# Routing weights applied to each expert's output by VectorE instead of to its activations by GpSimd

## The chip, the cores and the metric

The program runs on the eight cores of one Trainium2 chip. Each core works alone on half of one batch's sequence: 1,024 tokens of 256 features. The metric is the device time of the slowest core in microseconds. Names of engines: TensorE (PE in the profile, its weight loads PEld), VectorE (DVE), ScalarE (ACT), GpSimd (POOL), SyncE (SP).

## What is computed

A transformer layer: two branches of attention with a feed-forward part, a layer norm, then a mixture of experts and a last layer norm. The change touches the mixture alone. With `xf` the normalised tokens:

```
cw = (one_hot(topk_idx, E) * topk_w[..., None]).sum(1)      # 4 of 16 experts a token, weights sum to 2.5
act = silu(einsum('nh,eih->nei', xf, Wg)) * einsum('nh,eih->nei', xf, Wu)
y = einsum('nei,ne,ehi->nh', act, cw, Wd)                    # every expert, weighted by cw
shared = silu(xf @ Ws_g.T) * (xf @ Ws_u.T) @ Ws_d.T
x = layernorm(x + (x + y + shared))
```

All 16 experts are computed for every token; a token's weight is zero for the 12 that it doesn't use. The shared expert has twice an expert's width and is handled as two units without a weight.

## The kernel before

After attention a core has its tokens in two chunks of 512 (`CHUNKS`). The rest runs in three periods, -1, 0 and 1, each a loop over slots `u` from 0 to 25 on every engine. Slots 0 to 7 are the feed-forward units of the next chunk, slots 8 to 25 the 18 expert units of the present one (`NF` = 8, `UNITS` = 26, `SHARED` = 2). Period -1 holds feed-forward units only, period 0 ("the first period" of experts) both, period 1 ("the second") experts only. While period 0 computes the experts of chunk 0, it also normalises chunk 1 and routes it, at the slots that `SLOT` lists.

Precision is kept by splitting every operand into a rounded high part and the remainder, so a product is three matmuls (`exact`, L1084 to L1086). One expert unit goes through these steps:

- TensorE, `up`: 12 matmuls of 512 columns into `p_unit`, one of two buffers; gate and up features of 128 rows by 512 tokens.
- ScalarE: silu of the gate half into `gated` (L1291).
- GpSimd, for the 16 routed experts: `gated` times the weights (L1668). They are wanted as one row along the tokens, copied to all 128 partitions. For that TensorE turns the token-wise weights `cw` (L1100), VectorE copies them out (L1558), SyncE stores them to DRAM and loads each expert's row back to all partitions, 32 loads of 256 KB (L1059) into two buffers.
- VectorE, `product`: the up half of `p_unit` times `gated` (L1379).
- ScalarE, `high_part`: the rounded product, `act_hi` (L1276).
- VectorE, `low_part`: the remainder, `act_lo` (L1387).
- TensorE, `down`: 12 matmuls of 256 columns into `p_acc`, the only such buffer, where all 18 units of a chunk are summed.

No engine has a planner. Each has its own instructions in a fixed order, written out in its `period`, and waits on counting semaphores. On TensorE a slot holds `up(u)` and then `down(u - 2)` (`LAG`). On VectorE a slot holds `low_part(u - 1)`, `product(u)`, the low weights and the normalising and routing steps. On ScalarE the order within a slot, cut to the experts, is

```
for u in range(UNITS):                                        # L1279
    act.wait_ge(up_done, P.unit(u) + 1)
    act.wait_ge(operand, P.unit(u) - 1)
    nc.scalar.activation(gated[side], p_unit[side][:, 0, :], ACT.Silu)   # L1291
    if u - 1 >= NF and u - 1 in P.units:
        high_part(P, u - 1)          # waits for product(u - 1), writes act_hi, L1276
```

In period 0 the low parts of the expert weights are made by VectorE, one unit a slot (`low_weights`, L1563), four slots ahead. After the last unit of a chunk VectorE adds twice the residual to `p_acc` in `fin` (`add_final`, L1569; for the last chunk in two halves, L1602), takes its statistics, GpSimd the inverse root, and SyncE stores it. In period 1 the routed experts come first and the two shared units last.

## Time and profile before

| | |
|---|---|
| median of 3 runs | 664.67 us (661.0 to 666.29) |
| the profiled execution | 666.08 us, span 664.3 us on the slowest core (core 0) |
| spans of the eight cores | 650.2 to 664.3 us |
| busy on core 0 | PE 610.4, DVE 493.1, ACT 384.2, POOL 168.5 us |
| the experts on core 0 | first period from 478.8, second from 576.1 to 655 us |
| TensorE's granted clock, mean of core 0 | 0.976 |

A profile is one execution, recorded on the slowest core. Times in a timeline count from the start of the span: start, duration (us), engine, line, operation, output <- input, partitions x elements, count, and in brackets how long the engine stood idle before and which instruction ended that. A row of stretches has the stretch, its length, then for PE, PEld, DVE, ACT and POOL the busy time with the number of instructions, the granted clock of TensorE as a share of 2.4 GHz (PEclk), the busy share of the DMA engines and what they moved; an engine without work in it can be missing.

### The profile page before, as it was taken

What the parts mean: (1) busy time and instruction counts of PE and PEld (TensorE: products, weight loads), DVE (VectorE), ACT (ScalarE), POOL (GpSimd) and SP (SyncE); (2) the same over time, 40 slices, a digit from 0 to 9 for tenths busy, and PEclk for the clock granted to TensorE, in tenths of its full rate; (3) what the DMA queues carried; (4) which work ended last, traced back from release to release, by engine and by line L of the source; (5) the groups of instructions that cost most, each with busy time, mean ns of one, the idle gap of its engine ahead of it and who ended that gap; (6) DMA issues with size and microseconds to landing.
All of it is one profiled execution on the core that took longest, in us unless ns stands there. A gap on an engine that the chain in (4) does not pass through costs nothing. (4 is left out here: it accounts for less than half of the span.)

```text
span 664.3 us, 10051 instructions; the slowest of 8 cores (650.2 to 664.3 us)
## 1 busy us (share of the span) xinstructions
PE 610.4 (92%) x3634; PEld 335.4 (50%) x3634; DVE 493.1 (74%) x665; ACT 384.2 (58%) x727; POOL 168.5 (25%) x208
## 2 busy tenths in 40 slices
PE   8997999999989999999999998899897898999994
PEld 4452333333323333333333332488776786888883
DVE  5568888877888988988978885368876869554444
ACT  3017887777777877878868878577531242222221
POOL 4994101121394430000000001222003523333220
PEclk9689999999999999999999999999897999999998
DMA  7545110000243321100000000291013122334321
GB/s 200 149 126 129 41 35 0 1 2 1 48 130 98 109 64 42 26 1 0 1 2 1 1 1 1 70 325 66 1 14 99 42 56 54 59 65 94 64 34 33
DMA packets 39753, 38.01 MB, mean 57 GB/s; under 512 B 24198, under 2 KB 28312, under 8 KB 39672
## 3 DMA queue, kind: packets, MB, share of 16 engines
q1 hardware_dynamic: 35544, 28.17, 18.2%
q0 software_dynamic: 4016, 9.19, 4.8%
q8 instruction: 30, 0.49, 0.3%
q14 instruction: 19, 0.16, 0.1%
q10 hardware_dynamic: 144, 0.00, 0.0%
HBM read 23.51 MB, written 1.11 MB: 37 GB/s over the span
## 5 line engine op out<-in xcount | busy, mean ns | idle before, releaser
L613 DVE TENSOR_REDUCE max_part<-p_pair 128x1 f32<-128x1024 f32 x256 | 305.4, 1221 | 57.9 <-PE p_pair L339 56.5
L590 ACT ACTIVATE prob<-p_score 128x512 f32<-128x512 f32 x512 | 270.8, 603 | 77.3 <-PE p_score L356 77.3
L339 PE MATMUL p_pair<-k_rows,q_rows 63*128 63x512 f32 x512 | 198.2, 467 | 18.4 <-ACT prob L590 5.2
L356 PE MATMUL p_score<-q_rows,k_rows 64*128 64x512 f32 x512 | 199.8, 464 | 2.8 <-ACT prob L590 2.8
L339 PEld LDWEIGHTS p_pair<-k_rows,q_rows 63*128 63x128 f32 x512 | 83.3, 187 | 192.1 <-ACT prob L590 143.1
L373 PE MATMUL p_av<-prob,v_ones 128*32 128x512 f32 x1024 | 136.4, 604 | 2.4 <-ACT prob L590 0.7
L356 PEld LDWEIGHTS p_score<-q_rows,k_rows 64*128 64x128 f32 x512 | 82.5, 184 | 12.8 <-ACT prob L590 12.5
L1387 DVE TENSOR_TENSOR act_lo<-gated,act_hi 128x512 fp32r<-128x512 f32 x52 | 48.3, 928 | 47.8 <-ACT act_hi L1276 47.6
L1291 ACT ACTIVATE gated<-p_unit 128x512 f32<-128x512 f32 x36 | 21.6, 599 | 106.2 <-PE p_unit L1086 83.8
L1668 POOL TENSOR_TENSOR gated<-gated,cw_all 128x512 f32<-128x512 f32 x32 | 43.9, 1376 | 112.6 <-ACT gated L1291 70.3
L1084 PE MATMUL p_unit<-h_feat,w_experts_high 128*128 128x512 f32 x144 | 58.2, 404 | 7.0 <-DVE gated L1379 7.0
L1085 PE MATMUL p_unit<-h_feat,w_experts_high 128*128 128x512 f32 x144 | 57.8, 401 | 0.0
L1086 PE MATMUL p_unit<-h_feat,w_experts_low 128*128 128x512 f32 x144 | 57.8, 401 | 0.0
L221 POOL DMA_DIRECT2D q_rows<-y_feat x96 | 46.0, 486 | 32.4 <-PE p_score L356 21.3
L1084 PE MATMUL p_acc<-w_experts_high,act_hi 128*128 128x256 f32 x144 | 41.5, 288 | 5.2 <-DVE act_lo L1387 5.1
L1276 ACT ACTIVATE act_hi<-gated 128x512 fp32r<-128x512 f32 x52 | 32.7, 628 | 22.9 <-DVE gated L1379 15.0
L830 POOL TENSOR_TENSOR z_scale<-z_var_eps,z_power 128x8 f32<-128x8 f32 x1 | 1.7, 1667 | 159.6 <-DVE z_var_eps L682 159.6
L1086 PE MATMUL p_acc<-w_experts_high,act_lo 128*128 128x256 f32 x144 | 40.6, 282 | 0.0
L1085 PE MATMUL p_acc<-w_experts_low,act_hi 128*128 128x256 f32 x144 | 40.5, 281 | 0.0
L373 PEld LDWEIGHTS p_av<-prob,v_ones 128*32 128x32 f32 x1024 | 20.8, 108 | 35.6 <-issue 19.5
L1379 DVE TENSOR_TENSOR gated<-p_unit,gated 128x512 f32<-128x512 f32 x36 | 24.6, 682 | 16.9 <-POOL gated L1668 16.8
L1084 PEld LDWEIGHTS p_unit<-h_feat,w_experts_high 128*128 128x128 f32 x144 | 27.6, 192 | 12.6 <-DVE gated L1379 7.7
(193 smaller groups left out, 704.2 us busy)
## 6 DMA issues: line engine op xcount, KB each, us to landing
cw_all<-cw_kept SPq DMA_DIRECT2D x32, 256.0 KB, 4.8
w_raw<-in_experts SPq DMA_DIRECT2D x17, 384.0 KB, 13.2
k_rows<-k_part SPq DMA_DIRECT2D x96, 64.0 KB, 2.1
q_rows<-y_feat POOLq DMA_DIRECT2D x96, 64.0 KB, 2.6
q_rows<-max_neg SPq DMA_DIRECT2D x128, 0.5 KB, 2.0
ff_raw<-in_ff POOLq DMA_DIRECT2D x8, 256.0 KB, 4.1
x_feat<-in_x_feat SPq DMA_DIRECT2D x4, 256.0 KB, 5.7
x_in<-in_x_own SPq DMA_DIRECT2D x2, 512.0 KB, 7.2
```

The source lines that it names most:

```text
L221: queue.dma_start(qs[SIDE * half + j:SIDE * (half + 1):ROW_STEP, h, :].bitcast(F32), q_part[part][h:DH:H, :].bitcast(F32)).then_inc(done, 16)
L339: done = nc.tensor.matmul(banks[:, side, :], qs[row:row + MAX_ROW, h, q0:q0 + T], ks[row:row + MAX_ROW, h, kc * C:(kc + 1) * C], start=Tru ...
L356: nc.tensor.matmul(bank[:, :], ks[row:row + SIDE, h, key:key + T], qs[row:row + SIDE, h, c * C:(c + 1) * C], start=True, stop=True).then_i ...
L373: last = nc.tensor.matmul(p_av[32 * j:32 * j + 2 * DK, :], va[branch][:, col:col + 2 * DK], prob[quad % 2][:, j, :], start=(quad == 0), st ...
L590: nc.scalar.activation(prob[k // QUAD % 2][:, k % QUAD, :], bank[:, :], ACT.Exp, scale=1.0 / DK ** 0.5).then_inc(act_read, 1)
L613: nc.vector.reduce_max(mpart[n % 2][:, t, kc:kc + 1], pair, AX.X).then_inc(dve_read, 1)
L1084: nc.tensor.matmul(dst, lhs[0], rhs[0], start=start, stop=False)
L1085: nc.tensor.matmul(dst, lhs[0], rhs[1], start=False, stop=False)
L1086: return nc.tensor.matmul(dst, lhs[1], rhs[0], start=False, stop=stop)
L1276: nc.scalar.activation(act_hi[side][:, :], gated[side][:, :], ACT.Copy).then_inc(high_made, 1)
L1387: nc.vector.tensor_tensor(act_lo[side][:, :], gated[side][:, :], act_hi[side][:, :].bitcast(F32), ALU.subtract).then_inc(operand, 1)
L1668: nc.gpsimd.tensor_tensor(gated[side][:, :], gated[side][:, :], cwb[:, n % CW_BUFS, :], ALU.mult).then_inc(weighted, 1)
```

## The change

The weights are no longer multiplied into the activations. Each routed expert's down products are now a group of their own in `p_acc`: the first of its matmuls starts the buffer afresh. When the group is done, VectorE takes it out, in four instructions of 128 tokens by 256 features: `z = p_acc * cw + z`, with the weight as a scalar of each partition, since in `p_acc` the tokens lie on the partitions. The two shared units form one group, taken as `z = 2 z + p_acc` in two instructions. TensorE waits for the take of the group before (`taken`) ahead of each group's first matmul. VectorE's take of unit `u - 3` (`TAKE_LAG`) stands in slot `u` between `low_part(u - 1)` and `product(u)`. The turning of the weights, their way through DRAM, the row buffers and GpSimd's multiplication are gone, as is the final addition; the statistics of the last norm read `z` itself, and begin at slot 10 instead of 9. In both periods the shared units come first. GpSimd makes the low parts of the last eight units' weights, one in each of the slots 10 to 17 of period 0, each after `up_done` of that slot. ScalarE's program is as it was. Cut to its core:

```diff
-CW_BUFS = 2
+GROUPS = E + 1
+LOW_BY_DVE = 10
...
-SLOT = dict(f_add=8, f_stats=9, f_scale=9, f_norm=11,
...
+SLOT = dict(f_stats=10, f_scale=10, f_norm=12,
...
-TURNS = [("h", 0), ("h", 1), ("gate", 0), ("cw", 0)]
-FIRST_TURNS = [("first_h", 0), ("first_h", 1), ("first_gate", 0), ("first_cw", 0)]
+TURNS = [("h", 0), ("h", 1), ("gate", 0)]
+FIRST_TURNS = [("first_h", 0), ("first_h", 1), ("first_gate", 0)]
...
+TAKE_LAG = LAG + 1
...
-        e = u - NF
-        return e if self.i + 1 < CHUNKS else (e + SHARED) % NX
+        return u - NF
+    def group(self, u):
+        return self.i * GROUPS + max(self.expert(u) - SHARED + 1, 0)
...
-            def keep_weights(c):
-                sp.dma_start(cw_kept[c, :, :], cw_rows[rows_of(c), :]).then_inc(cw_stored, 16)
-                sp.wait_ge(cw_stored, 16 * (c + 1))
...
-                    sp.wait_ge(ring_read, P.ring("first_cw") + 1)
-                    keep_weights(0)
-                for r in range(E if P.experts else 0):
-                    n = P.i * E + r
-                    if n >= CW_BUFS:
-                        sp.wait_ge(weighted, n - CW_BUFS + 1)
-                    rows = cw_kept[P.i, r:r + 1, :].broadcast_to([128, C])
-                    sp.dma_start(cwb[:, n % CW_BUFS, :], rows).then_inc(cw_loaded[n % CW_BUFS], 16)
-                    if P.i == 0 and r == CW_BUFS - 1:
-                        load_x(1)
-                    if r == 6 and P.prev:
-                        store(P.num(-1))
-                if P.routes:
-                    sp.wait_ge(ring_read, P.ring("cw") + 1)
-                    keep_weights(P.num(1))
+                    sp.wait_ge(cw_ready, 1)
+                    load_x(1)
...
-                    if P.i == 0:
+                    if P.i == 0 and e < LOW_BY_DVE:
                         pe.wait_ge(lo_made, e + 1)
+                    elif P.i == 0:
+                        pe.wait_ge(lo_made_late, e + 1 - LOW_BY_DVE)
                     for i in range(2):
...
-                if u == NF:
-                    if P.next:
-                        pe.wait_ge(r_added, P.num(2))
-                    else:
-                        pe.wait_ge(f_added, P.num())
+                if u == NF and P.next:
+                    pe.wait_ge(r_added, P.num(2))
+                if u >= NF and P.expert(u) != SHARED - 1 and P.group(u):
+                    pe.wait_ge(taken, P.group(u))
+                first = u in (0, NF) or u >= NF + SHARED
+                done = u == NF - 1 or u >= NF + SHARED - 1
                 ws, col = (w2, u * D) if u < NF else (wx, x_col(P.expert(u), 2))
...
-                                 [w_[:, col:col + D] for w_ in ws], u in (0, NF) and t % 2 == 0,
-                                 u in (NF - 1, UNITS - 1) and t % 2 == 1)
+                                 [w_[:, col:col + D] for w_ in ws], first and t % 2 == 0, done and t % 2 == 1)
...
-                if P.expert(u) >= SHARED:
-                    dve.wait_ge(weighted, P.i * E + P.expert(u) - SHARED + 1)
-                else:
-                    dve.wait_ge(silu_done, P.i * NX + u - NF + 1)
+                dve.wait_ge(silu_done, P.i * NX + u - NF + 1)
...
-                if P.prev and u == SLOT["f_add"]:
-                    add_final(P)
                 if P.prev and u == SLOT["f_stats"]:
-                    dve.wait_ge(f_added, P.num())
-                    statistics("f", tiles(fin))
+                    dve.wait_ge(taken, P.i * GROUPS)
+                    statistics("f", tiles(z_of(P.i - 1)))
                 if P.prev and u == SLOT["f_norm"]:
-                    normalise("f", tiles(fin), P.num(-1)).then_inc(f_ready, 1)
+                    normalise("f", tiles(z_of(P.i - 1)), P.num(-1)).then_inc(f_ready, 1)
                 c = P.num(1)
...
+            def take_group(P, u, tiles=range(TC)):
+                e, z = P.expert(u), z_of(P.i)
+                if e < SHARED:
+                    for t in tiles[::2]:
+                        last = nc.vector.scalar_tensor_tensor(out=z[:, t:t + 2, :], in0=z[:, t:t + 2, :], scalar=2.0,
+                                                              in1=p_acc[:, t:t + 2, :], op0=ALU.mult, op1=ALU.add)
+                else:
+                    dve.wait_ge(cw_ready, P.i + 1)
+                    dve.wait_ge(taken, P.group(u))
+                    for t in tiles:
+                        last = nc.vector.scalar_tensor_tensor(out=z[:, t, :], in0=p_acc[:, t, :],
+                                                              scalar=cw[P.i][:, t, e - SHARED:e - SHARED + 1],
+                                                              in1=z[:, t, :], op0=ALU.mult, op1=ALU.add)
+                return last
+            def take_behind(P, u):
+                e = P.expert(u) - TAKE_LAG
+                if e < 0 and not P.prev:
+                    return
+                if e < 0:
+                    P, e = Period(P.i - 1), e + NX
+                if e == SHARED - 2:
+                    return
+                dve.wait_ge(down_done, P.unit(NF + e) + 1)
+                take_group(P, NF + e).then_inc(taken, 1)
...
                     if u in P.units and u >= NF:
+                        take_behind(P, u)
                         product(P, u)
-                    if P.i == 0 and 0 <= u + LOW_AHEAD - NF < NX:
+                    if P.i == 0 and 0 <= u + LOW_AHEAD - NF < LOW_BY_DVE:
                         low_weights(u + LOW_AHEAD - NF)
...
-            dve.wait_ge(f_stored, 16 * (CHUNKS - 1))
+            P = Period(CHUNKS - 1)
+            for u in range(UNITS, UNITS + TAKE_LAG - 1):
+                take_behind(P, u)
             for half, (done, n) in enumerate(((half_done, 1), (down_done, units_before(CHUNKS)))):
                 dve.wait_ge(done, n)
                 ts = slice(half * TC // 2, (half + 1) * TC // 2)
-                nc.vector.scalar_tensor_tensor(out=fin[:, ts, :], in0=z_of(CHUNKS - 1)[:, ts, :], scalar=2.0,
-                                               in1=p_acc[:, ts, :], op0=ALU.mult, op1=ALU.add).then_inc(f_added, 1)
-                dve.wait_ge(f_added, CHUNKS + half)
-                statistics("f", tiles(fin)[ts], half * TC // 2)
+                take_group(P, UNITS - 1, range(TC)[ts]).then_inc(f_added, 1)
+                dve.wait_ge(f_added, half + 1)
+                statistics("f", tiles(z_of(P.i))[ts], half * TC // 2)
...
-                    if u in P.units and u >= NF and P.expert(u) >= SHARED:
-                        r, side = P.expert(u) - SHARED, P.side(u)
-                        pool.wait_ge(silu_done, P.i * NX + u - NF + 1)
-                        n = P.i * E + r
-                        pool.wait_ge(cw_loaded[n % CW_BUFS], 16 * (n // CW_BUFS + 1))
-                        nc.gpsimd.tensor_tensor(gated[side][:, :], gated[side][:, :], cwb[:, n % CW_BUFS, :], ALU.mult
-                                                ).then_inc(weighted, 1)
+                    e = u - NF + LOW_BY_DVE - 2
+                    if P.i == 0 and LOW_BY_DVE <= e < NX:
+                        pool.wait_ge(up_done, P.unit(u) + 1)
+                        pool.wait_ge(hi_made, 2 * (e + 1))
+                        nc.gpsimd.tensor_tensor(w_low[:, cols_of[e]], w_raw[:, cols_of[e]], wx[0][:, cols_of[e]].bitcast(F32),
+                                                ALU.subtract).then_inc(lo_made_late, 1)
```

## Rows read from the trace of the kernel before

**Rows 1.** Stretches of core 0: the experts' first and second period.
```profile
core 0: us, PE busy (x) PEld busy (x) DVE busy (x) ACT busy (x) POOL busy (x), PEclk, DMA share, GB/s
478.80:576.10 97.30, 85.42 (x474) 72.20 (x473) 73.35 (x129) 29.53 (x50) 27.83 (x19) 0.96 0.24 52
576.10:647.50 71.40, 71.40 (x410) 62.46 (x409) 34.78 (x49) 19.22 (x34) 22.80 (x18) 1.00 0.33 65
```

**Rows 2.** Timeline of core 0: the last round of the second period, and the end.
```profile
647.53 0.39 PE L1084 MATMUL p_unit<-h_feat,w_experts_high 128*128 128x512 f32 x1
...
650.31 0.28 PE L1084 MATMUL p_acc<-w_experts_high,act_hi 128*128 128x256 f32 x1
...
650.51 0.60 ACT L1291 ACTIVATE gated<-p_unit 128x512 f32<-128x512 f32 x1 [3.08 <-PE p_unit L1086]
651.00 0.62 ACT L1276 ACTIVATE act_hi<-gated 128x512 fp32r<-128x512 f32 x1
...
651.66 0.69 DVE L1387 TENSOR_TENSOR act_lo<-gated,act_hi 128x512 fp32r<-128x512 f32 x1 [2.91 <-ACT act_hi L1276]
652.27 0.68 DVE L1379 TENSOR_TENSOR gated<-p_unit,gated 128x512 f32<-128x512 f32 x1
653.65 0.69 DVE L1387 TENSOR_TENSOR act_lo<-gated,act_hi 128x512 fp32r<-128x512 f32 x1 [0.70 <-ACT act_hi L1276]
...
654.39 0.39 PE L1084 MATMUL p_acc<-w_experts_high,act_hi 128*128 128x256 f32 x1 [0.30 <-DVE act_lo L1387]
...
655.48 0.69 DVE L1602 SCALAR_TENSOR_TENSOR x_in<-z_tok,p_acc 128x512 f32<-128x512 f32 x1 [1.14 <-PE p_acc L1086]
```

**Rows 3.** Stretches of core 0, p_turn alone: TensorE turns tokens; products of the gate.
```profile
533.57:534.36 0.79, 0.79 (x8) 0.79 (x8) 0.00 (x0) 0.16 (x1) 1.00 0.00 0
538.65:541.24 2.59, 2.59 (x24) 2.59 (x24) 0.00 (x0) 0.00 (x0) 1.00 0.16 36
```

**Rows 4.** Timelines: first weights on core 0; TensorE's pauses on cores 0, 3, 4, 2, 7.
```profile
500.77 2.49 POOL L1668 TENSOR_TENSOR gated<-gated,cw_all 128x512 f32<-128x512 f32 x2 [34.44 <-DMA cw_all<-cw_kept]
...
502.88 0.80 PE L1084 MATMUL p_unit<-h_feat,w_experts_high 128*128 128x512 f32 x1 [5.74 <-DVE gated L1379]
...
494.82 0.80 PE L1084 MATMUL p_unit<-h_feat,w_experts_high 128*128 128x512 f32 x1 [3.90 <-DVE gated L1379]
...
494.54 0.50 PE L1084 MATMUL p_unit<-h_feat,w_experts_high 128*128 128x512 f32 x1 [3.90 <-DVE gated L1379]
...
491.19 0.50 PE L1084 MATMUL p_unit<-h_feat,w_experts_high 128*128 128x512 f32 x1 [2.17 <-DVE gated L1379]
...
493.20 0.50 PE L1084 MATMUL p_unit<-h_feat,w_experts_high 128*128 128x512 f32 x1 [2.41 <-DVE gated L1379]
```

**Rows 5.** Stretches of 6 us after these pauses, cores 0, 3, 4, 2, 7.
```profile
502.88:508.88 6.00, 6.00 (x16) 4.89 (x17) 5.93 (x16) 1.08 (x2) 1.10 (x2) 0.50 0.28 89
...
494.82:500.82 6.00, 6.00 (x20) 4.94 (x21) 5.93 (x16) 1.26 (x3) 1.10 (x2) 0.59 0.33 89
...
494.54:500.54 6.00, 6.00 (x25) 5.07 (x26) 5.93 (x16) 1.73 (x3) 1.10 (x2) 0.72 0.38 89
...
491.19:497.19 6.00, 6.00 (x25) 5.05 (x26) 5.93 (x14) 1.73 (x3) 1.67 (x2) 0.72 0.38 122
...
493.20:499.20 6.00, 6.00 (x32) 5.19 (x33) 5.93 (x15) 1.73 (x3) 1.10 (x2) 1.00 0.31 89
```

**Rows 6.** Timeline of VectorE, core 0: scalar_tensor_tensor of 128x256.
```profile
507.99 1.67 DVE L1352 SCALAR_TENSOR_TENSOR z_tok<-z_tok,r_mean_var,affine 128x256 f32<-128x256 f32 x4
```

**Rows 7.** Timeline of TensorE, core 0: down products after a wait, and the next up.
```profile
553.99 0.39 PE L1084 MATMUL p_acc<-w_experts_high,act_hi 128*128 128x256 f32 x1 [1.32 <-DVE act_lo L1387]
...
555.53 0.39 PE L1084 MATMUL p_unit<-h_feat,w_experts_high 128*128 128x512 f32 x1
```

**Rows 8.** Timelines of core 0: GpSimd beside VectorE's remainder.
```profile
513.59 1.29 POOL L1668 TENSOR_TENSOR gated<-gated,cw_all 128x512 f32<-128x512 f32 x1 [2.79 <-ACT gated L1291]
...
514.07 1.37 DVE L1387 TENSOR_TENSOR act_lo<-gated,act_hi 128x512 fp32r<-128x512 f32 x1 [1.24 <-ACT act_hi L1276]
```

More of the change, by code:

```diff
@@ L971, in experts @@
         gated = [sb(f"gated{i}", [128, C]) for i in range(2)]
-        cwb = sb("cw_all", [128, CW_BUFS, C])
-        cw_kept = nc.dram_tensor("cw_kept", (CHUNKS, E, C), F32, kind="Internal").ap()
         NORMS = "zrsf"
@@ L991, in experts @@
         wsum = sb("w_sum", [T, TC])
-        cw = sb("cw_tok", [T, TC, E])
-        cw_rows = sb("cw_rows", [32 * (OCH - 1) + E, C])
-        rows_of = lambda c: slice(32 * c, 32 * c + E)
+        cw = [sb(f"cw_tok{c}", [T, TC, E]) for c in range(OCH)]
         ecmp = [x[:, k * C:(k + 1) * C].bitcast(BF16).rearrange("p (t i j) -> p t i j", t=TC, i=E) for k in range(2)]
@@ L1035, in store @@
                 sp.wait_ge(f_ready, c + 1)
-                sp.dma_start(out[row:row + C, :].rearrange("(t p) f -> p t f", p=T), fin[:, :, :]
+                sp.dma_start(out[row:row + C, :].rearrange("(t p) f -> p t f", p=T), z_of(c)
                              ).then_inc(f_stored, 16)
-            def keep_weights(c):
-                sp.dma_start(cw_kept[c, :, :], cw_rows[rows_of(c), :]).then_inc(cw_stored, 16)
-                sp.wait_ge(cw_stored, 16 * (c + 1))
             load_x(0)
@@ L1074, in _ @@
                 sp.dma_start(out[row:row + C // 2, :].rearrange("(t p) f -> p t f", p=T),
[L1075 removed]
+                             z_of(CHUNKS - 1)[:, half * tiles:(half + 1) * tiles, :]).then_inc(f_stored, 16)
             sp.wait_ge(f_stored, 16 * (CHUNKS + 1))
@@ L1093, in bank_of @@
                 return p_ring[P.bank(job, j)]
-            def turn_weights(P, job, c):
-                pe.wait_ge(cw_ready, c + 1)
-                bank = bank_of(P, job)
-                for t in range(TC):
-                    last = nc.tensor.transpose(bank[0:E, t * T:(t + 1) * T], cw[:, t, :], ident[:, :])
-                last.then_inc(ring_full, 1)
             def turn_tokens(P, job, src):
@@ L1564, in low_weights @@
                                         ALU.subtract).then_inc(lo_made, 1)
-            def add_final(P):
-                dve.wait_ge(down_done, units_before(P.i))
-                nc.vector.scalar_tensor_tensor(out=fin, in0=z_of(P.i - 1), scalar=2.0, in1=p_acc[:, :, :],
-                                               op0=ALU.mult, op1=ALU.add).then_inc(f_added, 1)
             def period(P):
```

34 lines of the change are left out of this document (12 added, 22 removed).

## The prediction

> **What bounds the kernel now.** I read the stage of the experts first, as stretches of core 0. In the second period (the last chunk's 18 experts) TensorE is busy for all of its 71.40 us, at full clock, and VectorE for 34.78: 17 rounds of 4.20 us, each the up products of one expert (2.78, from p_unit to p_acc) and the down products of an earlier one. The first period takes 97.30 us for 18 rounds; 18 x 4.20 and two transposing jobs that stay as they are (0.79 + 2.59 = 3.4) make 79.0, so 18.3 us are lost there [rows 1, 2, 3]. The largest piece is one wait of 5.74 us, while GpSimd stands 34.44 us for the first weight row sent through DRAM; after it TensorE ran 6 us at a granted 0.50 [rows 4, 5]. The change takes that wait away.
>
> Then I read the order within one round, in the last one of the second period [rows 2]. The up products of u begin at 647.53. ScalarE takes silu(u) at 650.51, as soon as they end, and only then, at 651.00, the rounding of expert u-1 (act_hi), which stands behind silu(u) in its program. VectorE's remainder of u-1 (act_lo) follows at 651.66, 4.13 us after the round began, and the product of u after that. Today this lateness costs nothing: TensorE needs the remainder of u-1 only a round later.
>
> **The change, part by part.** Units are numbered as in the code; 8 to 25 are the experts of a period.
>
> *The new wait.* p_acc is one buffer, and every group now starts it afresh, so the down products of u-2 wait until VectorE has taken u-3. On TensorE they stand in slot u right behind the up products of u. VectorE's take of u-3 stands in slot u too, but behind the remainder of u-1, which waits for act_hi of u-1, which waits behind silu(u), which waits for the up products of u. So a ring closes: up(u), silu(u), act_hi(u-1), act_lo(u-1), take(u-3), down(u-2), up(u+1). Everything behind the waiting down products on TensorE, the next up products first, waits too, and ScalarE and VectorE after those. VectorE's free time doesn't help, since it waits in order.
>
> The length of a ring, from the start of up(u):
> - 4.13 to the start of act_lo(u-1), and 0.61 until VectorE's next instruction starts (651.66 to 652.27) [rows 2].
> - The take is four scalar_tensor_tensor of 128x256. No row has this form reading PSUM. Four of them from SBUF took 1.67; one of 128x512 from PSUM took 0.69 with a constant in the scalar's place, so four half as long lie between 2 x 0.69 = 1.4 and 4 x 0.69 = 2.8. I take 1.67, the same size and the same kind of scalar [rows 2, 6].
> - 0.05 from VectorE's end to TensorE's start (653.65 + 0.69 to 654.39), and 1.54 for down products that start after a wait until the next up (553.99 to 555.53) [rows 2, 7].
>
> Sum 8.00 us instead of 4.20. TensorE stands for 6.46 - 2.98 = 3.5 us of each. The two other products of VectorE, its low weights and the routing of the next chunk lie in what VectorE has left (8.0 - 0.61 - 1.67 - 0.68 = 5.0 a ring), so I cost them at nothing; were the ring short, they would be the cover that is gone.
>
> *How many rings.* First period: slots 12 to 25, so 14 (the down products of 8 and 9 wait for no take). Second: the first slot has its take ready early, since the remainder before it waits for no new up products, and the shared expert in slot 11 has no take: 18 slots less 2, of which the last runs into the end, so 15 rings and two rounds of 4.20 before the last up products. With the last one, 30 pauses.
>
> *GpSimd's low weights.* Eight subtractions of 128x768, one a slot from 10 to 17, beginning when silu begins. A 128x512 of GpSimd took 1.29, so about 1.9; act_lo beside it took 1.37 instead of 0.69, being held to its end [rows 2, 8]. So act_lo, wanted 1.15 after silu starts, is held about 0.8 in slots 12 to 17: 6 x 0.8 = 4.8; bounds 0 and, if the bias addition on GpSimd gets in ahead once more, about 8. They are needed eight slots later, so nobody waits for them, and on VectorE they save only free time.
>
> *What goes.* The weights' turn, copy, two stores to DRAM and 32 loads on SP, GpSimd's multiplications, and the final addition leave; SP keeps the second load of x behind the weights' semaphore, five slots before its reader. Of all this the 5.74 lies on the path, with the slow stretch behind it. The first chunk's statistics move two slots later on an idle stretch of VectorE, and its store ends long before the kernel does.
>
> *The end.* Only the last two takes and down products follow the last up products, but now in turn. From up(25): take(22) ends at 6.4; product, act_hi and act_lo of 25 take 2.07 (652.27 to 654.34), to 8.4; take(23) to 10.1; down(24) 1.7, take(24) 1.7, to 13.5; the first half of down(25) is ready 1.09 after its start (654.39 to 655.48), at 14.6. From there to the end of the span 664.3 - 655.48 = 8.8, and 0.3 for four small takes in place of two larger: 23.7, against 664.3 - 647.53 = 16.8 now [rows 2].
>
> **The sum.** up(12) starts at 502.88 - 5.74 = 497.1. First period: 14 x 8.0 = 112.0, less 0.4 for the shared take (two of 0.69), plus 4.8 and 3.4: 616.9. Second: 15 x 8.0 + 2 x 4.2 = 128.4: 745.3. End 23.7: **769.0 us at full clock**.
>
> *The clock.* Here the trace has only bounds. After pauses of TensorE of 2.41 and 2.17 us the six us that followed had a granted clock of 1.00 and 0.72, after two of 3.90 us 0.59 and 0.72, after 5.74 us 0.50: losses of 0, 1.7, 2.5, 1.7 and 3.0 us, by (1 - clock) x 6, a fall to 1.2 GHz for part of the time [rows 4, 5]. For 3.5 us I take 1.5, the middle between the two pairs (0.85 and 2.1); the straight line gives 1.8, but those losses are summed over 6 us of unbroken work, and a ring has 4.5. 30 x 1.5 = 45: **span 814**. The profiled execution took 666.08 for a span of 664.3, and the median of the runs is 1.4 below it: 814 + 1.8 - 1.4, about **815 us**, 150 more than now.
>
> **The rivals.**
> 1. *Every pause costs 3.0*, as the one of 5.74 did: 769 + 90 = 859. Against it: the nearest rows are 1.7 and 2.5. This is also what the Trainium skill states ("TensorE: Matmul & The Clock Gate", section "HAM oscillation — how this bites in real kernels"): a kernel whose short bursts of matmuls alternate with waits can be throttled again at every wait, so that each burst starts slow. The trace bears it out for both pauses of 3.90, and for one of the two shorter ones.
> 2. *The clock holds*, as after the pause of 2.41: 769 us. For it: work returns every 8 us.
> 3. *The ring doesn't close, and the time is not slower.* Place: VectorE's take in slot u. If it ends before up(u) does (2.78 us after it starts), TensorE goes on at 4.20 a round. Then 5.74 + 3.0 come back, and up to the whole 18.3, less the 6.9 of the longer end: 653 to 663. For it: VectorE is busy only half of the second period. Against it: all rows of act_hi there stand behind silu [rows 2], and the change leaves ScalarE's order alone.
> 4. *A short wait only*: were act_hi(u-1) done before silu(u), the take would end at about 3 us and cost some 0.5 a round, 30 x 0.5 = 15 over rival 3's upper end: about 675.
>
> **Numbers.** Forecast 0.72, rival 1 0.10, rival 2 0.08, rival 3 0.08, rival 4 0.02. The range reaches from rival 2 (769) to 2.5 lost at every pause (769 + 75, 845); with what the forecast loses at its edges it leaves out about 2 in 10. One per cent, 6.6 us, is about what a measurement of this kernel can tell from no change. Rival 3 is split: faster 0.04, within 0.04; slower 0.92.
>
> **What would show it.** In the changed trace the p_acc matmuls that begin a group should wait about 3.5 us, about 30 times, for VectorE's scalar_tensor_tensor on z_tok; act_lo should stand right before that take and act_hi right behind silu; rounds of 8 us or more in both periods; four takes of about 1.67; a granted clock well under 1.00 from slot 12 on; act_lo held behind GpSimd in six slots; and no wait of 5.7 for the first weights. It is wrong if rounds of 4.2 us go on in the second period: then the take is reached earlier than ScalarE's order says. If rounds are near 8.0 but the total isn't, the clock's term is the one that was mis-sized.

## The result, and the profile after

The changed kernel takes **826.69 us** (median of 4 runs, 822.79 to 839.0) against 663.0 us (661.0 to 666.29) for the kernel before on the same chip: 1.2443 times as long [1.2358, 1.2528]. The forecast was 815 us, its range 769 to 845. The profiled execution of the changed kernel took 826.77 us, with a span of 825.0 on core 2; the other cores lie between 811.6 and 822.7. In some runs some of the cores are held at a lower granted clock than the others and the time is longer; the ratios leave such runs out, which keeps one of the four runs of e3 below (the other three took 846 to 850 us) and gives e10, where two cores or more had a mean granted clock under 0.94 in each of its six runs, no ratio at all.

First the stretches of core 2, cut where those of the kernel before were: first period of the experts, second period, end (columns as there).

```profile
core 2: us, PE busy (x) PEld busy (x) DVE busy (x) ACT busy (x) POOL busy (x), PEclk, DMA share, GB/s
483.30:648.80 165.50, 106.41 (x467) 89.71 (x466) 84.16 (x173) 28.98 (x50) 19.65 (x11) 0.82 0.01 4
648.80:797.80 149.00, 95.49 (x410) 78.76 (x410) 49.91 (x109) 19.07 (x34) 1.01 (x1) 0.83 0.01 4
797.80:825.00 27.20, 11.35 (x49) 9.44 (x48) 12.18 (x33) 1.74 (x3) 1.49 (x2) 0.69 0.06 20
```

Against [rows 1] the first period grew from 97.3 to 165.5 us, the second from 71.4 to 149.0. TensorE, busy without a gap in the second period before, now stands for 53.5 of 149 us, and its granted clock over the stretch is 0.83 instead of 1.00. VectorE works 49.9 us instead of 34.8, still only a third of the time: no engine is full, so it is worth looking for a chain.

The waits from 483.30 to 825 name it (engine, line waited for: us in total, times, longest us).

```profile
ACT gated L1264 <- PE p_unit L1067: 246.7, 34, 11.6
DVE act_lo L1355 <- ACT act_hi L1249: 176.2, 34, 7.6
PE p_acc L1065 <- DVE z_tok L1535: 108.6, 30, 4.2
PE p_acc L1065 <- DVE z_tok L1527: 10.0, 2, 6.8
PE p_acc L1065 <- DVE act_lo L1355: 2.6, 1, 2.6
```

TensorE waits for the take (L1535, and L1527 for the shared group), VectorE for act_hi, ScalarE for the up products: each for the next, once around. One turn of this ring at full clock, from the timeline of core 2:

```profile
638.38 0.35 PE L1065 MATMUL p_acc<-w_experts_high,act_hi 128*128 128x256 f32 x1 [3.59 <-DVE z_tok L1535]
...
639.87 0.39 PE L1065 MATMUL p_unit<-h_feat,w_experts_high 128*128 128x512 f32 x1
...
642.85 0.60 ACT L1264 ACTIVATE gated<-p_unit 128x512 f32<-128x512 f32 x1 [6.91 <-PE p_unit L1067]
643.34 0.62 ACT L1249 ACTIVATE act_hi<-gated 128x512 fp32r<-128x512 f32 x1
644.00 0.69 DVE L1355 TENSOR_TENSOR act_lo<-gated,act_hi 128x512 fp32r<-128x512 f32 x1 [5.17 <-ACT act_hi L1249]
644.60 1.66 DVE L1535 SCALAR_TENSOR_TENSOR z_tok<-p_acc,cw_tok,z_tok 128x256 f32<-128x256 f32 x4
646.17 0.68 DVE L1347 TENSOR_TENSOR gated<-p_unit,gated 128x512 f32<-128x512 f32 x1
646.40 0.35 PE L1065 MATMUL p_acc<-w_experts_high,act_hi 128*128 128x256 f32 x1 [3.59 <-DVE z_tok L1535]
```

From one group's first matmul to the next are 8.02 us, where [rows 2] had rounds of 4.20. act_lo starts 4.13 after the up products (639.87 to 644.00), to the hundredth what it was before. The take follows right behind it, and TensorE starts 0.14 after the take. The product (L1347) plays no part; its operands were ready 2.7 us earlier, but it stands behind the take in VectorE's program.

What a pause costs in clock is seen in the starts of the groups in the second period, all behind a pause of the same length (timeline of TensorE, core 2):

```profile
740.75 0.36 PE L1065 MATMUL p_acc<-w_experts_high,act_hi 128*128 128x256 f32 x1 [3.59 <-DVE z_tok L1535]
748.78 0.36 PE L1065 MATMUL p_acc<-w_experts_high,act_hi 128*128 128x256 f32 x1 [3.59 <-DVE z_tok L1535]
758.36 0.36 PE L1065 MATMUL p_acc<-w_experts_high,act_hi 128*128 128x256 f32 x1 [3.59 <-DVE z_tok L1535]
767.94 0.55 PE L1065 MATMUL p_acc<-w_experts_high,act_hi 128*128 128x256 f32 x1 [3.59 <-DVE z_tok L1535]
778.33 0.36 PE L1065 MATMUL p_acc<-w_experts_high,act_hi 128*128 128x256 f32 x1 [3.59 <-DVE z_tok L1535]
```

The turns last 8.03, 9.58, 9.58 and 10.39 us, and this sequence repeats from 703 to 806. The stretches of these four turns show that the difference goes with the granted clock (the column behind POOL):

```profile
740.75:748.78 8.03, 4.44 (x24) 3.59 (x25) 2.85 (x7) 1.12 (x2) 0.00 (x0) 1.00 0.00 0
748.78:758.36 9.58, 5.98 (x25) 4.98 (x25) 2.87 (x7) 1.11 (x2) 0.00 (x0) 0.82 0.00 0
758.36:767.94 9.58, 5.99 (x24) 4.82 (x25) 2.85 (x7) 1.12 (x2) 0.00 (x0) 0.74 0.00 0
767.94:778.33 10.39, 6.79 (x25) 5.66 (x25) 2.87 (x7) 1.11 (x2) 0.00 (x0) 0.75 0.01 2
```

TensorE is busy 4.44 us of the first turn and 5.98 to 6.79 of the others, with the same pause ahead of each. Over the ring's 8.02 a pause costs 0, 1.6, 1.6 and 2.4 us, 1.4 in the mean.

The first period also holds two stalls that the forecast did not have (timeline of core 2, slots 10 to 12):

```profile
494.71 1.80 POOL L1652 TENSOR_TENSOR w_experts_low<-w_raw,w_experts_high 128x768 fp32r<-128x768 f32 x1 [23.94 <-PE p_unit L1067]
494.86 1.71 DVE L1415 TENSOR_SCALAR cw_tok<-w_selected 128x64 f32<-128x64 f32 x1
...
497.22 0.58 PE L1065 MATMUL p_acc<-w_experts_high,act_hi 128*128 128x256 f32 x1 [2.59 <-DVE act_lo L1355]
...
506.83 1.39 DVE L1306 BATCH_NORM_STATS2 r_stats<-z_tok 128x6 f32<-128x256 f32 x4
...
508.75 1.67 DVE L1325 SCALAR_TENSOR_TENSOR z_tok<-z_tok,r_mean_var,affine 128x256 f32<-128x256 f32 x4
...
510.45 2.17 DVE L1355 TENSOR_TENSOR act_lo<-gated,act_hi 128x512 fp32r<-128x512 f32 x1
512.54 1.27 DVE L1527 SCALAR_TENSOR_TENSOR z_tok<-z_tok,p_acc 128x512 f32<-128x512 f32 x2
...
513.96 0.55 PE L1065 MATMUL p_acc<-w_experts_high,act_hi 128*128 128x256 f32 x1 [6.80 <-DVE z_tok L1527]
```

cw_tok, an instruction on 128x64 that takes 0.20 us by itself, lasts nearly as long as GpSimd's low weights beside it; act_lo stands behind it, and TensorE waits 2.59 us. In slot 12 the statistics and r_norm of the next chunk, and an act_lo held to 2.17 us, stand ahead of the first take: 6.80. The same take of the shared group in the second period, with none of these ahead of it, ends a pause of 3.22.

### The profile page after: what moved, and what is told of

It is laid out like the page before. It is cut to its first block and busy times, and to the rows that moved or that the text cites. A ratio compares the mean times of both kernels' runs of the same rounds, so it can differ in the third digit from the quotient of the medians.

```text
span 825.0 us, 10133 instructions; the slowest of 8 cores (811.6 to 825.0 us)
## 1 busy us (share of the span) xinstructions
PE 662.4 (80%) x3626; PEld 373.1 (45%) x3626; DVE 523.8 (63%) x784; ACT 383.3 (46%) x727; POOL 138.7 (17%) x184
## 5 line engine op out<-in xcount | busy, mean ns | idle before, releaser
L1355 DVE TENSOR_TENSOR act_lo<-gated,act_hi 128x512 fp32r<-128x512 f32 x52 | 41.8, 804 | 181.6 <-ACT act_hi L1249 181.3
L1065 PE MATMUL p_acc<-w_experts_high,act_hi 128*128 128x256 f32 x144 | 54.2, 377 | 121.2 <-DVE z_tok L1535 108.6
L1065 PEld LDWEIGHTS p_acc<-w_experts_high,act_hi 128*128 128x128 f32 x144 | 36.9, 256 | 134.9 <-issue 131.8
L1065 PE MATMUL p_unit<-h_feat,w_experts_high 128*128 128x512 f32 x144 | 66.7, 463 | 0.0
L1066 PE MATMUL p_unit<-h_feat,w_experts_high 128*128 128x512 f32 x144 | 65.2, 453 | 0.0
L1067 PE MATMUL p_unit<-h_feat,w_experts_low 128*128 128x512 f32 x144 | 64.3, 446 | 0.0
L1535 DVE SCALAR_TENSOR_TENSOR z_tok<-p_acc,cw_tok,z_tok 128x256 f32<-128x256 f32 x128 | 53.0, 475 | 4.6 <-PE p_acc L1067 4.6
L1067 PE MATMUL p_acc<-w_experts_high,act_lo 128*128 128x256 f32 x144 | 52.6, 365 | 0.0
L1066 PE MATMUL p_acc<-w_experts_low,act_hi 128*128 128x256 f32 x144 | 51.8, 360 | 0.0
L1249 ACT ACTIVATE act_hi<-gated 128x512 fp32r<-128x512 f32 x52 | 32.5, 626 | 19.0 <-PE p_acc L1067 18.3
L1067 PEld LDWEIGHTS p_acc<-w_experts_high,act_lo 128*128 128x128 f32 x144 | 39.1, 272 | 0.0
L1066 PEld LDWEIGHTS p_acc<-w_experts_low,act_hi 128*128 128x128 f32 x144 | 38.5, 268 | 0.1
```

Of the source, the lines that this page charges most:

```text
L1065: nc.tensor.matmul(dst, lhs[0], rhs[0], start=start, stop=False)
L1066: nc.tensor.matmul(dst, lhs[0], rhs[1], start=False, stop=False)
L1067: return nc.tensor.matmul(dst, lhs[1], rhs[0], start=False, stop=stop)
L1249: nc.scalar.activation(act_hi[side][:, :], gated[side][:, :], ACT.Copy).then_inc(high_made, 1)
L1355: nc.vector.tensor_tensor(act_lo[side][:, :], gated[side][:, :], act_hi[side][:, :].bitcast(F32), ALU.subtract).then_inc(operand, 1)
L1535: last = nc.vector.scalar_tensor_tensor(out=z[:, t, :], in0=p_acc[:, t, :], scalar=cw[P.i][:, t, e - SHARED:e - SHARED + 1], in1=z[:, t, : ...
```

## The experiments

My theory is the ring: ScalarE puts act_hi of unit u - 1 behind silu of u, VectorE puts the take behind that act_lo, and one accumulator makes TensorE wait for the take. The rivals are that the take is simply too much work or too slow, that starting p_acc afresh for every group costs TensorE its time, that GpSimd's new work holds VectorE, and that the clock accounts for more than the ring. The table gives for the slowest core of each profiled execution the length of the first period (from the start of up(8) to that of the next chunk's up(8)), the 17 rounds from there to up(25), and the rest of the span, read off the starts of the up products; the ratio is that of the timed runs against the kernel before on the same chip.

| kernel | first period | 17 rounds | from up(25) | ratio to before |
|---|---|---|---|---|
| before | 97.3 | 71.4 | 16.8 | 1 |
| changed | 165.5 | 149.0 | 27.2 | 1.2443 [1.2358, 1.2528] |
| e1, take first | 110.4 | 75.9 | 23.4 | 1.0430 [1.0371, 1.0488] |
| e2, act_hi first | 109.4 | 81.3 | 23.0 | 1.0552 [1.0519, 1.0586] |
| e12, both moves | 103.4 | 72.5 | 21.7 | 1.0171 [1.0100, 1.0241] |
| e3, pauses filled | 147.6 | 129.3 | 26.2 | (one run) |
| e4, no GpSimd low weights | 162.2 | 149.1 | 27.2 | 1.2344 [1.2257, 1.2432] |
| e5, e12 and steps spread | 99.6 | 72.5 | 21.4 | 1.0184 [1.0134, 1.0234] |
| e6, e12 and halves | 98.4 | 71.4 | 19.2 | 1.0101 [1.0073, 1.0128] |
| e7, all edits | 92.2 | 72.2 | 16.9 | 0.9983 [0.9938, 1.0028] |
| e8, e5 without GpSimd low weights | 99.1 | 72.5 | 22.4 | 1.0127 [1.0067, 1.0188] |
| e9, e7 without GpSimd low weights | 94.8 | 71.4 | 16.9 | 1.0064 [1.0023, 1.0104] |
| e11, e7 with these later | 93.4 | 71.4 | 17.0 | 0.9989 [0.9955, 1.0023] |

**The ring opened at one place, at the other, at both.** e1 moves the take ahead of act_lo in VectorE's program:

```
+    if u in P.units and u >= NF:
+        take_behind(P, u)
     if u - 1 >= NF and u - 1 in P.units:
         low_part(P, u - 1)
     if u in P.units and u >= NF:
-        take_behind(P, u)
         product(P, u)
```

> The changed kernel with one thing moved: on VectorE the take of unit u-3 stands ahead of the remainder (act_lo) of u-1 instead of behind it. Same instructions, same counts. Theory of the ring: the take no longer waits for silu(u) and act_hi(u-1), so it ends about 1.7 us into the up products of u and the pause of 3.6 us before each group is gone; what is left is a looser ring over two rounds, 4.13 + 0.61 + 0.65 + 1.67 + 0.05 + 1.54 = 8.65, or 4.3 us a round. Second period about 75 us from up(8) to up(25) instead of 149, clock back at 1.00 there, total 655 to 680 us. Rival (VectorE has too little time for 128 more instructions, wherever they stand; or the group-wise start of p_acc itself costs TensorE): the order changes little, 800 us or more.

e2 moves act_hi of u - 1 ahead of silu(u) in ScalarE's program, and leaves VectorE's order:

```
     for u in range(UNITS):
+        if u - 1 >= NF and u - 1 in P.units:
+            high_part(P, u - 1)
         if u in P.units:
...
-        if u - 1 >= NF and u - 1 in P.units:
-            high_part(P, u - 1)
```

> The changed kernel with one thing moved: on ScalarE the rounding (act_hi) of unit u-1 stands ahead of silu(u) instead of behind it. VectorE's order is that of the changed kernel. Theory of the ring: act_lo(u-1) and the take no longer wait for the up products of u; counted from the start of up(u-1) the take ends at 2.98 + 0.62 + 0.68 + 0.65 + 0.65 + 1.67 = 7.3, and the next but one up products start at 8.8: 4.4 us a round, about 0.1 above the other order. Total 660 to 690 us. Rival (VectorE short of time, or the group-wise start itself): 800 us or more. If this one breaks the ring and the move on VectorE doesn't, or the other way round, the ring was drawn wrongly.

e12 has both.

> Both moves together: on VectorE the take before the remainder, on ScalarE the rounding before silu. Theory of the ring: nothing of round u then stands ahead of the take, it ends at about 6.1 of the 7.0 us that TensorE gives it, and the second period runs at 4.20 us a round. Total 650 to 672 us, some 3 to 6 us less than with either move alone; the first period keeps waits in the slots where VectorE has 2 to 4 us of normalising or routing. Rival (VectorE short of time): like the changed kernel.

Each move alone takes away about four fifths of the loss: the ratio falls from 1.244 to 1.043 and 1.055, with as many takes of the same length and groups that still start afresh. So the rivals that the take is too much work and that the fresh start costs TensorE fall, and the order is shown to be the cause. In e2 one link of the ring is left, and the timeline of its second period shows what it is worth:

```profile
656.78 0.35 PE L1065 MATMUL p_acc<-w_experts_high,act_hi 128*128 128x256 f32 x1 [0.38 <-DVE z_tok L1535]
...
658.54 0.63 ACT L1249 ACTIVATE act_hi<-gated 128x512 fp32r<-128x512 f32 x1 [1.51 <-PE p_acc L1067]
659.20 0.69 DVE L1355 TENSOR_TENSOR act_lo<-gated,act_hi 128x512 fp32r<-128x512 f32 x1 [1.38 <-ACT act_hi L1249]
659.81 1.65 DVE L1535 SCALAR_TENSOR_TENSOR z_tok<-p_acc,cw_tok,z_tok 128x256 f32<-128x256 f32 x4
...
661.61 0.36 PE L1065 MATMUL p_acc<-w_experts_high,act_hi 128*128 128x256 f32 x1 [0.39 <-DVE z_tok L1535]
```

act_hi now waits for the end of the down products, as it must (they read its buffer), act_lo and the take follow, and a round is 4.83 us: a wait of 0.38, 0.63 us in all more than 4.20. The granted clock stays at 1.00 between 600 and 650. With both moves, the stretches of e12 (core 3, its slowest) are:

```profile
477.70:581.20 103.50, 87.61 (x467) 74.04 (x466) 84.60 (x181) 30.23 (x50) 20.55 (x11) 0.93 0.02 6
581.20:653.70 72.50, 71.88 (x411) 62.32 (x410) 51.16 (x110) 20.98 (x34) 1.38 (x1) 1.00 0.02 8
653.70:675.40 21.70, 8.87 (x50) 7.70 (x48) 12.40 (x34) 1.87 (x3) 1.48 (x2) 0.83 0.07 25
```

The second period is within 1.1 us of [rows 1], at full clock, with 16 us more of VectorE's work in it. All three came out slower than I had written: by the ratios and some 664 us for before they are 692, 700 and 675, that is 12, 10 and 3 us above the upper ends. I had counted the ring alone, and in e2 without act_hi's wait for the down products (4.4 us a round instead of 4.83); the waits that are left in e12 lie in slots 10, 12, 15 and 20 to 22 of the first period, and at the end.

**The clock.** e3 keeps the ring and puts 12 matmuls that nobody reads into each pause, on the other up buffer:

```
+def fill(P, u):
+    pe.wait_ge(product_made, P.i * NX + u - NF)
...
+            for _ in range(3):
+                nc.tensor.matmul(p_unit[other][:, i, :], wx[0][:, cols], hT[P.i % 2][0][:, k, :],
+                                 start=True, stop=True)
...
+    if P.experts and u in P.units and (u >= NF + 4 or P.prev and u in (NF + 1, NF + 2)):
+        fill(P, u)
```

> The changed kernel, with 12 matmuls of 512 columns more in each of its 30 pauses, written to the p_unit buffer that the next up products start afresh; they wait only for the product that has long read it, and take 12 x 0.233 = 2.8 of the pause's 3.6 us. Their results are never read. Theory (the pauses themselves are what brings the granted clock down): the rounds stay at 8.0 us as the ring is untouched, the clock in the second period goes from 0.8 to 1.00, and the total falls by what the clock had cost, 1.3 us a round or about 40 us, to some 787 us (775 to 800). Rival (the clock falls for another reason, such as the load itself): no gain, 820 us or more. If the prediction's 1.5 us a pause is right the gain is 45.

785.55 us, by the one run that counts. Its stretches (core 3):

```profile
478.00:640.00 162.00, 138.82 (x696) 115.39 (x696) 93.22 (x199) 31.97 (x55) 19.84 (x11) 0.96 0.01 4
640.00:740.00 100.00, 89.85 (x457) 73.77 (x455) 38.04 (x86) 14.55 (x26) 1.01 (x1) 1.00 0.02 6
```

A turn is 8.04 us there, as in the changed kernel at its best, so the ring does not depend on the clock; the clock is 1.00 between 640 and 740. Both periods and the end take 303.1 us instead of 341.7, so filling the pauses gave back 38.6 us, 1.3 for each of the 30. The 117.6 us by which 303.1 still exceeds the 185.5 of the kernel before are there at a granted clock of 0.96 and 1.00 in the two periods, so the rival by which the clock accounts for more than the ring falls; so does the one that it holds.

**GpSimd's low weights.** e4 gives all 18 back to VectorE (`LOW_BY_DVE = NX`).

> The changed kernel with all 18 low weights on VectorE again, as before the change; the moved routing weights stay. Ring theory (act_hi behind the next silu, the take behind act_lo, one accumulator): the ring stays at 8.02 us, and GpSimd's share gives back only what it lengthens: the pauses of 4.15 us in slots 13 to 17 go to 3.59 (5 x 0.56 = 2.8), cw_tok in slot 10 takes 0.20 instead of 1.71 (1.5), the pause of slot 12 shrinks by about 1, so 5 to 6 us: 821 (816 to 825), ratio about 1.235. Rival A, that GpSimd's instructions are a main cause (VectorE held while they run): under 790. Rival B, that VectorE has no room for the 8 low weights of 0.87 us that come back: 7 us slower, 830 to 836.

The waits of e4 (core 1), to be held against those of the changed kernel:

```profile
PE p_acc L1065 <- DVE z_tok L1535: 105.8, 30, 3.7
PE p_acc L1065 <- DVE z_tok L1527: 10.0, 2, 6.7
PE p_acc L1065 <- DVE act_lo L1355: 1.1, 1, 1.1
```

2.8 us less at L1535: five pauses fall from 4.15 to 3.59. And 1.5 less at act_lo, since cw_tok takes 0.20 again. The pause of slot 12 stays at 6.73, against what I wrote: now the bias that GpSimd adds to x holds the same act_lo, to 2.71 us. So GpSimd's part costs some 4 us of the 160 by the trace; the intervals of the two ratios overlap. VectorE's eight extra subtractions add no wait.

**What keeps e12 above the kernel before.** Three kernels on the same chip. e5 spreads VectorE's steps for the next chunk:

```
-    r_add=8, r_stats=11, r_scale=11, r_norm=11, r_shift=14, s_stats=14, s_scale=14, s_norm=15,
+    r_add=8, r_stats=9, r_scale=9, r_norm=10, r_shift=14, s_stats=15, s_scale=15, s_norm=16,
...
-    route_groups=19, route_mask=19, route_experts=20, route_ties=21, route_weights=22)
+    route_groups=19, route_mask=20, route_experts=21, route_ties=22, route_weights=23)
```

> Both moves (the take ahead of act_lo, act_hi ahead of the next silu), and VectorE's steps for the next half's routing set into slots of their own: r_stats 9, r_norm 10 (no take stands there yet), s_stats 15, s_norm 16, the routing's five steps 19 to 23. Theory: with the ring open, what is left in the first period (103.5 us against 97.3) is steps ahead of a take on VectorE; the waits of 3.54 (slot 12), 3.64 (slot 15) and 2.92 (slot 20) go to under 1.5 each, 7 us less: 668 (665 to 671), ratio 1.005 to 1.012. Rival, that what is left is the GpSimd low weights holding VectorE, or the single accumulator whatever stands ahead of the take: 673 to 677, the waits move to other slots.

It came out at 1.018, not below e12, though its first period is 3.8 us shorter in the profile. The waits of slots 15 and 20 shrank as expected (3.64 to 1.66, 2.92 to 0.83), but slot 12 got worse, 6.58 us, and the timeline of core 6 says why:

```profile
497.15 6.25 POOL L1653 TENSOR_TENSOR w_experts_low<-w_raw,w_experts_high 128x768 fp32r<-128x768 f32 x3
497.68 6.40 DVE L1325 SCALAR_TENSOR_TENSOR z_tok<-z_tok,r_mean_var,affine 128x256 f32<-128x256 f32 x4
```

r_norm, 1.67 us before [rows 6], now meets three of GpSimd's low weights and takes 6.40. What my theory had as the cause, steps ahead of the take, was one part of it; the rival, GpSimd holding VectorE, was the other.

e6 leaves the steps and hands p_acc over in halves of two token tiles, with a semaphore each for "made" and "taken".

```
     for t in range(TC):
+        if t % 2 == 0 and u >= NF and P.expert(u) != SHARED - 1 and P.group(u):
+            pe.wait_ge(taken[t // 2], P.group(u))
...
+    for half, made in enumerate((half_made, down_done)):
+        dve.wait_ge(made, P.unit(NF + e) + 1)
+        take_group(P, NF + e, range(TC)[half * 2:half * 2 + 2]).then_inc(taken[half], 1)
```

> Both moves, and the accumulator handed over in halves (two token tiles each, a bank of its own): the take of the first half starts when half of the down product is done, and the next down product starts when the first half is taken. Theory: the hand-over down product, take, down product shortens by about 0.8 us each way where it decides; in the rounds at 4.20 us nothing changes; the seven waits left in the first period lose 0.8 each (5 us), the two in the tail (3.17 and 1.84) some 2 us together: 668 (665 to 671). Rival, that the waits left are those of act_lo and of work ahead of the take, which a shorter hand-over does not touch: 673 to 677.

Ratio 1.0101, some 670.7 us at 664 for before, at the upper end of the 665 to 671 written: the first period and the end lose 5.1 and 2.5 us against e12, as the theory said. The start of the experts differs by up to 11 us between these slowest cores (476.6 to 487.6), so stages are compared here rather than spans.

e7 has all of these, takes group 23 ahead of the last act_lo, and starts GpSimd's low weights two slots later.

> Both moves, the spread steps, the accumulator in halves, the take of unit 23 ahead of the last act_lo but none, and GpSimd's low weights two slots later, so that cw_tok has VectorE to itself. Theory: the parts add, since each touches other waits: 675 less 7 (steps), less 2 to 3 (halves, tail), less 1.5 (cw_tok): 664 (659 to 667), which is the kernel before within 1% (ratio 0.995 to 1.005). Rival, that they do not add, one wait replacing another: 668 to 673, ratio over 1.006.

Ratio 0.9983 [0.9938, 1.0028]: no difference from the kernel before can be measured. The first period is 5.1 us shorter than before's, the end the same. The largest wait left (3.22 us, slot 15) has the same cause as e5's; its timeline (core 2) shows which instructions of VectorE GpSimd holds and which it doesn't:

```profile
510.30 3.11 POOL L1623 TENSOR_TENSOR x_in<-x_in,affine 128x1024 f32<-128x1024 f32 x1
511.08 1.65 DVE L1535 SCALAR_TENSOR_TENSOR z_tok<-p_acc,cw_tok,z_tok 128x256 f32<-128x256 f32 x4
512.64 1.31 DVE L1354 TENSOR_TENSOR act_lo<-gated,act_hi 128x512 fp32r<-128x512 f32 x1
513.36 2.31 POOL L1656 TENSOR_TENSOR w_experts_low<-w_raw,w_experts_high 128x768 fp32r<-128x768 f32 x1
513.88 0.68 DVE L1346 TENSOR_TENSOR gated<-p_unit,gated 128x512 f32<-128x512 f32 x1
514.48 4.22 DVE L1332 SCALAR_TENSOR_TENSOR z_tok<-z_tok,r_scale,x_in 128x256 f32<-128x256 f32 x4
```

The take and the product, which read one operand from PSUM, run at their 1.65 and 0.68 us beside GpSimd. act_lo and r_shift (L1332), which read both from SBUF, take 1.31 and 4.22 instead of 0.68 and 1.67.

**Can the hold be placed better?** e8 and e9 are e5 and e7 with all low weights on VectorE.

> The kernel with both moves and the spread steps, and all low weights on VectorE. Theory (GpSimd holds VectorE's instructions that have both operands in SBUF): r_norm, which took 6.40 us under three low weights of GpSimd, takes 1.67, and the pause of 6.58 in slot 12 goes to 1.9; r_shift goes from 2.65 to 1.7 or so but for the bias of x, which stays on GpSimd. The 8 low weights of 0.87 that VectorE takes back cost 0.5 to 0.9 in each of the slots 15 to 21 that hold a step already, some 3 us. In sum 2 to 3 us less: 672 to 676, ratio about 1.014. Rival, that r_norm was long for another reason (the statistics, the power on GpSimd): r_norm stays over 5 us and the time rises to 680.

> The kernel with all edits, and all low weights on VectorE. Theory: r_shift's 4.22 us go to 2.7 (the bias of x stays on GpSimd), its pause of 3.22 to about 1.7; the 8 low weights of 0.87 on VectorE lengthen the waits of slots 15 to 21 by some 3 us. In sum 0 to 3 us more than the kernel with all edits: 663 to 667, ratio 1.00 to 1.006. Rival, that GpSimd's low weights only cost: 659 to 661, ratio 0.992 or less.

e8 came out at 1.0127, near what was written, but not by the way written: r_norm fell from 6.40 to 3.82 only, as it now stands beside the bias of x (2.88 us on GpSimd, which no longer waits for TensorE's units). e9 is at 1.0064, just above what was written; its first period is 2.6 us longer than e7's. In it the pause of slot 15 fell from 3.22 to 0.73, but that of slot 12 grew from 1.26 to 3.40, since r_norm meets the bias of x there too (3.81 us), and the waits of slots 16 to 22 grew by 3.7 us, with the eight subtractions now in slots 14 to 21. Whether GpSimd's share of the low weights is worth anything with the ring open stays unclear: without it e8 is faster than e5 and e9 slower than e7, and in both pairs the intervals overlap. e10 sets GpSimd's eight by hand, after e7:

```
-    e = u - NF + LOW_BY_DVE - 4
-    if P.i == 0 and LOW_BY_DVE <= e < NX:
+    for e in LOW_SLOT.get(u, ()) if P.i == 0 else ():
...
+LOW_SLOT = {11: (10, 11), 12: (12, 13), 17: (14, 15), 18: (16, 17)}
```

> The kernel with all edits, GpSimd's 8 low weights set two each in slots 11, 12, 17 and 18, where VectorE runs no step with both operands in SBUF. Theory: r_shift is held by nothing but the bias of x (4.22 to 2.7 or less), its pause of 3.22 goes to 1.7; act_lo and VectorE's own low weights of slots 11 and 12 are held by up to 1 us each, hidden in rounds without a take. In sum 1.5 to 3 us less than the kernel with all edits: 660 to 662, ratio 0.994 (0.988 to 0.998). Rival, that the long hold moves with the work to slots 11 and 12: a pause of 2 us or more there and the time at 663 or above.

As far as the waits go, the rival was right; its median, 680.31 us, decides nothing, for the reason given with the result. On core 0, whose granted clock was 0.95 in the first period and 1.00 in the second, the first period is 95.9 us against e7's 92.2: r_norm met four low weights in a row and TensorE paused for 9.54 us:

```profile
484.18 8.18 POOL L1656 TENSOR_TENSOR w_experts_low<-w_raw,w_experts_high 128x768 fp32r<-128x768 f32 x4
484.70 7.94 DVE L1325 SCALAR_TENSOR_TENSOR z_tok<-z_tok,r_mean_var,affine 128x256 f32<-128x256 f32 x4
```

I had counted slots on GpSimd as on VectorE. But GpSimd's slot 11 begins when TensorE has finished up(11), and VectorE was still in slot 10 then. e11 sets them behind the steps: `{16: (10,), 17: (11, 12), 18: (13, 14), 19: (15, 16), 20: (17,)}`.

> The kernel with all edits, GpSimd's 8 low weights set behind VectorE's steps for the next half: one in slot 16, two each in 17, 18 and 19, one in 20 (GpSimd counts slots by TensorE's units, and VectorE's steps of a slot come some 2 us after that; two each in 11 and 12 held r_norm for 7.94 us and made a pause of 9.54). Theory (a GpSimd instruction holds VectorE's with SBUF operands alone): r_norm and r_shift take 1.7 each (r_shift was 4.22), the pauses of 1.26 in slot 12 and 3.22 in slot 15 go under 0.8 each, the rest stays: 3 us less than the kernel with all edits (661 in undisturbed runs): 656 to 660, ratio 0.990 to 0.996, so faster than both kernels. Rival, that the hold moves again, to act_lo and the routing's steps in slots 17 to 21: the waits there grow by 3 us or more and the ratio stays at 0.998 or above.

r_shift takes 1.67 as expected, but r_norm 3.82: with no low weights on GpSimd ahead of it, the bias of x runs right behind r_scale and lands on r_norm (pause 3.40 in slot 12). Ratio 0.9989 [0.9955, 1.0023]: the hold moved again, as the rival had it, though to r_norm and not to slots 17 to 21, and the time stayed. No version with a ratio beats the kernel before; e7 and e11 draw level with it.

## Why the prediction was right, and where its terms were off

The mechanism held: order on ScalarE, order on VectorE and one accumulator make the ring, and e1, e2 and e12 show it by opening it. Point by point:

- **The ring**, 8.00 us: 8.02 measured, with act_lo at 4.13. The take, chosen at 1.67 between 1.4 and 2.8: 1.65 to 1.66. No row before showed a take from PSUM, so that this choice hit was in part luck: 30 takes at 1.4 would have made the forecast 8 us shorter, at 2.8 34 us longer. The pause, 3.5: 3.59. Thirty of them: 30 (28 behind L1535 and two behind L1527; two more waits behind L1535 lie in the tail).
- **GpSimd's low weights**, 6 x 0.8 = 4.8: in slots 13 to 17 five pauses longer by 0.56, 2.8 us, and in slot 12 an act_lo held for 1.5, 4.3 in all. One low weight takes 1.84 in the mean (1.9 forecast) and act_lo begins 1.10 after it (1.15 forecast), but act_lo ends only 0.55 after it, not a full 0.69. That step also failed in kind: I let GpSimd hold act_lo alone, and in slot 10 it held cw_tok, which cost 1.5 of the 2.59 us of waiting there (e4).
- **The steps of the next chunk at nothing.** This step failed. I counted VectorE's free time per ring (5.0 us), but r_stats and r_norm stand in slot 11 ahead of the act_lo and the take that TensorE waits for: a pause of 6.80 us in slot 12 instead of the 3.22 that this take costs in the second period. Of the 3.6 us between, 1.5 are the held act_lo of the point above and 2.1 the steps. The first period took 165.5 us from up(8) on, against 18.3 to up(12) and 140.8 from there (119.8 and 14 pauses of 1.5), 159.1: 6.4 more, of which 2.6 lie ahead of up(12), with the stall of slot 10, and 3.8 behind it.
- **The clock**, 1.5 a pause: 1.3 by e3. In the second period 15 turns took 9.25 in the mean instead of 9.5, and the two rounds without a pause 10.2 instead of 8.4, in part at the low clock: 149.0 against 150.9, 1.9 less. Rival 1 (3.0 at each pause) and rival 2 (none) are both excluded by the four turns shown above: a pause of one length costs between 0 and 2.4. That the cost was one constant was therefore wrong, though its mean came out. The rule of the Trainium skill that stood beside rival 1 ("TensorE: Matmul & The Clock Gate", section "HAM oscillation — how this bites in real kernels") is borne out in kind, in three pauses of four; "at every wait" is not what these rows show.
- **The end**, 23.7 and 1.5 of clock: 27.2, 2.0 us more. One wait was missing: act_hi of unit 25 reuses a buffer that the down products of 23 read, so it starts at 807.29, when they are done, and not behind its product at 805.99. Take(23) ends 4.82 us after take(22) instead of 3.7: 1.1 us. The rest I put down to the clock, 0.69 in the mean of that stretch, which no run tested apart.
- **The start.** The experts began at 483.3 on core 2 and at 478.8 on core 0 of the profile before. The forecast took the latter; the 4.5 us belong to attention, which the change leaves alone, and to another core being the slowest.

The sum closes: 4.5 + 6.4 - 1.9 + 2.0 = 11.0 us, from a span of 814 to 825.0. Only the 1.9 offset anything, so the closeness of the total owes little to errors that cancel. Rival 3 was the right picture of another kernel: if the take ends before the up products do, rounds of 4.20 go on. e12 is that kernel, and even so it was 1.7% slower, not faster: its first period is still 6.1 us longer than before's and its end 4.9. Rival 4 put the half-opened ring at some 0.5 us a round; e2's round costs 0.63, but its total is 5.5% above before, where rival 4 had 675 us, some 2%.

## What to carry to other kernels

When work is moved onto an engine with time to spare, write down for one round what stands ahead of it in that engine's program, what that in turn waits for, and whether the result is needed in the same round; if the list comes back to its beginning, the ring's length is the new round, and the engine's busy share is beside the point. Then the cure is order, not speed: moving two steps, the take and act_hi, each by one place took the second period from 149 us back to 72.5. An accumulator that is drained each round should be drained first of all in its consumer's program, and handed over by halves; a second accumulator was not tried here.

## What the runs showed of the hardware

**A fixed pause has a cyclic price in clock.** Eleven turns in a row with the same pause of 3.59 us run as 8.03, 9.58, 9.58 and 10.39 us in turn on core 2, so one pause in four is free there. The other cores of this execution show turns of the same lengths, mostly in this order. I had expected a constant. Filled pauses (0.88 us left in a turn of 8.04) cost nothing, nor did those of 0.38 in e2: the granted clock was 1.00 in both.

**Behind a queue of GpSimd's large instructions VectorE got one of its own through for each of theirs.** r_norm is four instructions, 1.67 us in all. Beside four low weights of GpSimd of 2.0 us they took 2042 ns each in e10, 7.94 in all, and beside three 6.40. A small instruction of VectorE was held as well: cw_tok (128x64) took 1.71 us instead of 0.20. A small one of GpSimd held nothing in these rows: beside r_scale (128x4, 1.18 us) r_norm took its bare 1.67. Instructions of VectorE that read one operand from PSUM were not held. The Trainium skill names a lock that bears on these rows ("SBUF — State Buffer", section "SBUF: two separate sides"): VectorE and GpSimd share a pair of SBUF ports under an exclusive lock for the length of an instruction, among others where VectorE has two SBUF inputs. The rows above agree, that of r_scale apart; that the take escapes, with p_acc in PSUM, fits this as well, and so the take's price of 1.67 stood although GpSimd worked beside it.
